# Summing the experts of a mixture on VectorE, between the steps of a scan

## Chip, cores and metric

The kernel runs on the 8 cores of one Trainium2 chip. Each core takes two of the 16 sequences and repeats all weights, so no core waits for another. The time is that of the slowest core, in microseconds on the device. Engines are TensorE (PE, its weight loads PEld), VectorE (DVE), ScalarE (ACT), GpSimd (POOL) and SyncE (SP).

## What is computed

The model has two layers, each of which mixes a branch of attention with a gate. The change lies in the first layer alone: a delta-rule attention and a mixture of eight experts with a shared ninth.

```python
xn = _layernorm(x, axis=-1)
s = _L0_attn_ref(xn, ...)          # states M run through the chunks of 64 tokens; a scan
g = _silu(_L0_ffn_ref(xn, ...))    # the mixture
x = x + s * g
...
# the mixture, for each token
cw = zeros((T, E)).at[arange(T)[:, None], idx].set(weights)   # two of eight experts have a weight
act = silu(einsum('th,ehf->tef', x, W1) + b1)
y = einsum('tef,efh->teh', act, W2) + b2
out = einsum('te,teh->th', cw, y)
out = out + 0.1 * (silu(x @ Ws1 + bs1) @ Ws2 + bs2)
```

All nine hidden layers are computed for all tokens, and the weights `cw` (zero for the experts that a token does not use, 0.1 for the shared one) are applied to the results.

## The kernel before

Everything that matters here is in one function, `inputs_and_experts`, the first stage of the program; the stages behind it begin after a barrier of all engines. The order of each engine's work is written by hand, in one block per engine, and semaphores connect the blocks.

**The experts.** 1024 tokens of a core are taken in 4 groups of 256, and each group passes through 9 experts: 36 turns, `turns[i] = (g, x)`. On TensorE a turn is `hidden(i)` (L578, 12 products of 256 columns, into banks 0 to 3) and `down(i)` (L591, 16 matmul instructions in the trace, into bank 4 or 5 by turns). TensorE's list runs `hidden(i + 1)`, `down(i)`, `hidden(i + 2)`, and so on; ahead of `down(33)` stands `chunk_scores` (L148, L151), work for the next stage. ScalarE applies silu to the hidden layer (`activate`, L449, four instructions), and scales the result of the turn before by the expert's weight, from PSUM into the buffer `ys` (`scale`, L459, two instructions of 128x128 with a weight per partition). GpSimd then adds `ys` to the running sum `acc` (L536, one instruction of 128x256). The first add of a group takes as its other operand the bias term, which TensorE computes from the weights and the experts' second biases (L649), and which ScalarE copies to `gate` (`take_late`, L437). After nine turns ScalarE applies silu to `acc` (`gate`, L465).

The waits between these: `down(i)` waits for `y_scaled` of turn i - 2, since both use one bank; `scale(i)` waits for the add of turn i - 2, as `ys` has two buffers; each add waits for the add before.

**The scan.** VectorE meanwhile runs `C1` = 32 steps of the recurrence over each half chunk (L377 to L397). A step is five operations for each of two groups of heads, ten instructions in turn: L386 multiplies the state by the keys (128x256), L388 reduces, L390 adds the value (128x16), L392 forms the outer product, L395 adds it to the state. Each waits for the one before of its own group of heads only. After the scan VectorE multiplies the two half chunks (L404 to L412), the states make a round trip through memory (SP, L279 and L281), seven steps over the chunks follow (L420, L423), then the first softmax difference of the next stage (L160), and the barrier.

**GpSimd's other work** stands among its adds: the low part of the last chunk of first-layer weights (`w1_low(2)`, L104, behind the add of turn 1), the low parts of three raw weights of the next layer (L104, behind the adds of turns 6, 8 and 10; ScalarE makes the high parts in turns 5, 7 and 9), tables of cosines and sines (L552, behind turn 11), and four spreads of keys (L120, two behind turn 20 and two behind turn 24). SP loads the raw weights (L273) once `w1_low` of the last chunk is done.

Of the kernel before, what the change touches and what calls it, by code (L numbers as in the profile page):

```python
# [10 lines left out]
ALU = mybir.AluOpType  # L11
ACT = mybir.ActivationFunctionType
# [4 lines left out]
P = 128  # L17
D = 128
T = 512
NB = 2  # L20
# [6 lines left out]
R0 = 2 * DH0  # L27
# [3 lines left out]
HPG = H0 // HG  # L31
GW = HPG * DH0
SUB = 2
C1 = C0 // SUB
# [8 lines left out]
GT = 2  # L43
GC = GT * P
# [154 lines left out]
def inputs_and_experts(nc, m, d):  # L199
    seqs = range(NB)  # L200
    ring = 4
    with stage(nc, "x_loaded", "wa_loaded", "wb_loaded", "w1_even", "w1_odd", "w2_loaded0", "w2_loaded1", "w2_loaded2", "raw_loaded",
               "tables_loaded", "var_ready", "rstd_ready", "half_ready", "ksum_ready", "knorm_ready", "spread_v", "dve_chain", "xn_ready",
               "in_psum", "taken", "late_in_psum", "late_taken", "x_high", "x_low", "kn_ready", "logit_ready", "exp_ready", "cw_ready",
               "sigmoid_ready", "rate_ready", "scan_in_psum", "scan_ready", "vtok_ready", "w1_high", "w1_low", "w_high", "w_low",
               "scan_even", "scan_odd", "hidden_done", "act_ready", "y_done", "y_scaled", "y_added", "gate_ready", "tables_ready", "kbd_ready", "chunks_ready", "m_stored", "steps_in"
               ) as (block, z):

        outputs = [(what, i, n) for what in ("xnT", "q", "kvg") for i in seqs for n in (range(NT) if what == "kvg" else (0,))]
# [7 lines left out]
        def wait_taken(e, what, i, n=0):  # L217
            if (what, i) in late:
                e.wait_ge(z["late_taken"], late[what, i] + 1)
            else:  # L220
                e.wait_ge(z["taken"], place[what, i, n] + 1)
# [7 lines left out]
        turns = [(g, x) for g in range(GROUPS) for x in range(NE)]  # L229
# [3 lines left out]
        def group(buf, g):  # L233
            return buf[:, g * GC:(g + 1) * GC]
# [51 lines left out]
        def _(e):  # L286
# [86 lines left out]
            def of_halves(name, h, t):  # L373

                return m[name][:].rearrange("p (s t w) -> p s t w", s=SUB, t=C1)[:, :, t, h * DH0:(h + 1) * DH0]

            for t in range(C1):  # L377
                for op in range(5):
                    for h in range(HPG):
                        if count[h]:  # L380
                            e.wait_ge(ends[h], count[h])
                        M, W = state("mem", h), state("mtmp", h)
                        M3, W3 = (a.rearrange("p (s d e) -> p s d e", s=SUB, d=R0) for a in (M, W))
                        u = m["mu"][:, h * SUB * R0:(h + 1) * SUB * R0].rearrange("p (s d) -> p s d", s=SUB)
                        if op == 0:
                            ins = e.tensor_tensor(W3, M3, of_halves("kac", h, t).unsqueeze(2).broadcast_to(shape), ALU.mult)  # L386
                        elif op == 1:
                            ins = e.tensor_reduce(u, W3, AX.X, ALU.add)  # L388
                        elif op == 2:
                            ins = e.tensor_tensor(u[:, :, 0:DH0], of_halves("vb", h, t), u[:, :, 0:DH0], ALU.add)  # L390
                        elif op == 3:
                            ins = e.tensor_tensor(W3, u.unsqueeze(3).broadcast_to(shape),  # L392
                                                  of_halves("kc", h, t).unsqueeze(2).broadcast_to(shape), ALU.mult)
                        else:
                            ins = e.tensor_tensor(M, M, W, ALU.add)  # L395
                        ins.then_inc(ends[h], 1)
                        count[h] += 1  # L397

            e.wait_ge(z["w_low"], len(raws))
            for h in range(HPG):  # L400
# [29 lines left out]
        def _(e):  # L430
# [18 lines left out]
                    e.activation(m["hact"][:, i % 2, f, :], m["bank"][:, 2 * (i % 2) + f // 2, (f % 2) * GC:(f % 2 + 1) * GC],  # L449
                                 ACT.Silu, bias=m["b1"][:, x * NF + f:x * NF + f + 1]).then_inc(z["act_ready"], 1)  # L450

            def scale(i):

                g, x = turns[i]
                e.wait_ge(z["y_done"], i + 1)
                if i >= 2:
                    e.wait_ge(z["y_added"], i - 1)
                for n in range(GT):
                    ins = e.activation(m["ys"][:, i % 2, n * P:(n + 1) * P], m["bank"][:, 4 + i % 2, n * P:(n + 1) * P], ACT.Copy,  # L459
                                       scale=m["cw"][:, g * GT + n, x:x + 1])  # L460
                ins.then_inc(z["y_scaled"], 1)

            def gate(g):
                e.wait_ge(z["y_added"], NE * (g + 1))
                e.activation(group(m["gate"], g), m["acc"][:], ACT.Silu).then_inc(z["gate_ready"], 1)  # L465
# [19 lines left out]
            for i in range(len(turns)):  # L485
                activate(i)
                if i == 0:
                    for s in seqs:
                        take_late(m["k4T"][:, s], "kT", s)
                if i == 1:  # L490

                    e.wait_ge(z["x_low"], 1)
                    for s in seqs:
                        take_late(m["cwT"][:, s], "cwT", s, slice(0, NE))

                    e.wait_ge(z["spread_v"], 16 * 4 * NB)
                    for s in seqs:
                        take_late(m["gate"][:, s * T:(s + 1) * T], "bias", s)
                if i == LAST_W1:
                    w1_high(last_chunk)  # L500
                if i >= NE and turns[i][1] == 1:
                    gate(turns[i][0] - 1)
                if i >= 1:
                    scale(i - 1)
                if i in RAW_TURNS:
                    src, name = raws[RAW_TURNS.index(i)]
                    e.wait_ge(z["raw_loaded"], 16 * len(raws))
                    e.activation(m[name + "H"][:], src, ACT.Copy).then_inc(z["w_high"], 1)
            scale(len(turns) - 1)
            gate(GROUPS - 1)  # L510

        @block.gpsimd
        def _(e):
# [11 lines left out]
            split(e, m["xH"][:], m["xL"][:], m["xnT"][:].rearrange("p i t -> p (i t)")).then_inc(z["x_low"], 1)  # L525
            w1_low(0)
            w1_low(1)
            for i, (g, x) in enumerate(turns):
                if x == 0:
                    if g:  # L530
                        e.wait_ge(z["gate_ready"], g)
                    wait_taken(e, "bias", NB - 1)
                else:
                    e.wait_ge(z["y_added"], i)
                e.wait_ge(z["y_scaled"], i + 1)
                e.tensor_tensor(m["acc"][:], group(m["gate"], g) if x == 0 else m["acc"][:], m["ys"][:, i % 2, :], ALU.add  # L536
                                ).then_inc(z["y_added"], 1)
                if i == LAST_W1 - 1:
                    w1_low(last_chunk)
                if i - 1 in RAW_TURNS:  # L540
# [22 lines left out]
        def _(e):  # L563
# [18 lines left out]
            def down(i):  # L582
                g, x = turns[i]
                if g == 0 and x % W1_CHUNK == 0:
                    e.wait_ge(z[f"w2_loaded{x // W1_CHUNK}"], 16)
                e.wait_ge(z["act_ready"], NF * (i + 1))
                if i >= 2:
                    e.wait_ge(z["y_scaled"], i - 1)
                for n in range(GT):
                    for f in range(NF):  # L590
                        ins = e.matmul(m["bank"][:, 4 + i % 2, n * P:(n + 1) * P],  # L591
                                       m["hact"][:, i % 2, f, n * P:(n + 1) * P], m["w2"][:, x, f, :],
                                       start=(f == 0), stop=(f == NF - 1))
                ins.then_inc(z["y_done"], 1)
# [1178 lines left out]
def program(nc, d, out):  # L1773
    m = dict(d=d, out_d=out)
# [19 lines left out]
    with ExitStack() as ctx:  # L1794
# [23 lines left out]
        with ExitStack() as first:  # L1818
# [1 line left out]
            sb(first, F32, ("w2", NE, NF, D), ("b1", NE * NF), ("cw", TT, NE), ("alpha", HPG), ("beta", HPG),  # L1820
               ("kc", C0 * GW), ("kac", C0 * GW), ("vb", C0 * GW), ("w1_raw", 2, W1_CHUNK, F0), ("lower", E, E), ("wqT0", D), ("wkvg", 2 * D + E), ("b2e", D),
               ("knorm", NB, NT, H0), ("lg", NB, NT, E), ("pr", NB, NT, E), ("r4", NB, NT),
               ("acc", GC), ("ys", 2, GC), ("mu", HPG * SUB * R0))
            carve("late", ("xnT", NB, T), ("kvg", NB, NT, 2 * D + E), ("kn", NB, NT, D))
            carve("late", ("kbd", 2, 2, H0 * C0))
            carve("late", ("xnT", NB, T), ("cosc", 2, NT, DH2), ("sinc", 2, NT, DH2), ("scale2", DEPTH, 2, DH2), ("scale2r", DEPTH, 2, DH2))
# [127 lines left out]
```

## Time and profile before

| | us |
|---|---|
| time, median of 3 runs | 659.89 (659.67 to 664.17) |
| profiled execution, span of the slowest core | 655.0 (cores 651.1 to 655.0) |
| TensorE busy | 526.9 (80%) |
| VectorE busy | 494.6 (76%) |
| ScalarE busy | 347.5 (53%) |
| GpSimd busy | 248.3 (38%) |
| the 72 scaling copies, ScalarE, L459 | 22.7 in all, 369 ns each |
| the 32 adds into `acc` that read `acc`, GpSimd, L536 | 28.0 in all, 876 ns each |

The span runs from the first to the last instruction of a core; the time of a run includes what lies around it. A time of its own for the profiled execution is not recorded, so the difference of 4.9 us between the median and its span stands for what lies around. The first stage takes the first 193 us of the span. Of a timeline, each row is one instruction or several alike (x2), with its start, its length, and in brackets how long its engine sat idle before and what ended that. "Releaser" names are inferred from semaphores.

### The profile page before, as it was taken

The page shows a single profiled execution, that of the slowest core. Times are in us where ns is not written, and L with a number is a line of the kernel's source. Part 1 is how long each engine was busy: PE and PEld are TensorE (multiplying, and loading weights), DVE is VectorE, ACT ScalarE, POOL GpSimd, SP SyncE. Part 2 cuts the span into 40 slices and gives each one's busy share as a digit, 9 for nine tenths or more (in the row PEclk, how much of TensorE's full clock was granted, in tenths as well). Part 3 has the DMA queues.
Part 4 walks back from the last instruction along what each step waited for, and adds up shares of the span by engine and source line. Part 5 has one row for each costly group of instructions (what it writes and reads, how often), then busy time and mean ns, then how long its engine had stood idle before and what let it go on. Part 6 is the DMA issues. An engine that isn't in the chain of part 4 may idle for free. (4 is left out here: it accounts for less than half of the span.)

```text
span 655.0 us, 12274 instructions; the slowest of 8 cores (651.1 to 655.0 us)
## 1 busy us (share of the span) xinstructions
PE 526.9 (80%) x4704; PEld 415.7 (63%) x4704; DVE 494.6 (76%) x890; ACT 347.5 (53%) x829; POOL 248.3 (38%) x165
## 2 busy tenths in 40 slices
PE   8669899999118868588989988748788989987855
PEld 7669899998104546365667666637565767665654
DVE  3999999999478778978789856244978788866233
ACT  4536766665113445555677756324555777655402
POOL 3304582541219544434555501042545555401021
PEclk9869899999659977988999999958989999999968
DMA  7682000000211000000000000020100000000001
GB/s 211 154 280 98 3 1 2 1 2 2 66 32 48 1 1 9 18 18 17 18 17 18 19 9 2 7 74 1 26 16 19 17 17 18 18 10 1 6 3 33
DMA packets 15447, 21.45 MB, mean 33 GB/s; under 512 B 5013, under 2 KB 10654, under 8 KB 15262
## 3 DMA queue, kind: packets, MB, share of 16 engines
q1 hardware_dynamic: 15390, 20.67, 11.4%
q8 instruction: 38, 0.62, 0.4%
q14 instruction: 19, 0.16, 0.1%
HBM read 14.45 MB, written 0.66 MB: 23 GB/s over the span
## 5 line engine op out<-in xcount | busy, mean ns | idle before, releaser
L1353 ACT ACTIVATE early<-bank,nmax 128x512 f32<-128x512 f32 (+3 forms) x128 | 66.1, 525 | 98.2 <-PE bank L1002 61.1
L1497 DVE TENSOR_REDUCE nmax<-bank 128x2 f32<-128x1024 f32 (+1 forms) x64 | 51.2, 821 | 39.0 <-PE bank L1169 39.0
L721 POOL TENSOR_TENSOR work<-work,sint 128x512 f32<-128x512 f32 x28 | 37.4, 1353 | 107.8 <-ACT work L706 105.5
L591 PE MATMUL bank<-w,turned 128*128 128x128 f32 x576 | 73.7, 284 | 2.9 <-issue 2.9
L591 PEld LDWEIGHTS bank<-w,turned 128*128 128x128 f32 x576 | 70.8, 200 | 4.1 <-issue 3.1
L449 ACT ACTIVATE turned<-bank,b 128x256 f32<-128x256 f32 x144 | 56.5, 479 | 22.0 <-PE bank L578 22.0
L112 POOL TENSOR_TENSOR nrm<-nrm,minus_half 128x16 f32<-128x16 f32 x16 | 58.8, 3675 | 3.5 <-DVE nrm L730 2.2
L536 POOL TENSOR_TENSOR acc<-acc,ys 128x256 f32<-128x256 f32 x32 | 28.0, 876 | 57.4 <-ACT ys L459 57.1
L1166 PE MATMUL bank<-qH,kH 64*128 64x512 f32 (+3 forms) x128 | 27.2, 421 | 28.1 <-DVE kL L105 14.1
L1451 POOL TENSOR_TENSOR early<-v,rsum 128x512 f32<-128x512 f32 x16 | 27.2, 1700 | 52.0 <-DVE rsum L1504 52.0
L578 PE MATMUL bank<-xH,w1H 128*128 128x256 f32 x144 | 43.8, 304 | 1.3 <-POOL w1L L104 1.3
L1002 PE MATMUL bank<-early 128*64 128x512 f32 (+3 forms) x256 | 44.6, 471 | 0.0
L120 POOL TENSOR_TENSOR late<-early,headsel 128x1024 f32<-128x1024 f32 x16 | 32.6, 2066 | 26.2 <-POOLq L91 25.1
L1166 PEld LDWEIGHTS bank<-qH,kH 64*128 64x128 f32 x128 | 12.3, 189 | 45.1 <-ACT early L1353 24.1
L578 PE MATMUL bank<-xH,w1L 128*128 128x256 f32 x144 | 40.7, 282 | 0.0
L578 PE MATMUL bank<-xL,w1H 128*128 128x256 f32 x144 | 40.6, 282 | 0.0
L386 DVE TENSOR_TENSOR s<-turned,kac 128x256 f32<-128x256 f32 x64 | 39.9, 664 | 0.0
L112 POOL TENSOR_TENSOR r<-r,minus_half 128x4 f32<-128x4 f32 x6 | 6.1, 1014 | 69.3 <-DVE r L1058 62.9
L395 DVE TENSOR_TENSOR turned<-turned,s 128x256 f32<-128x256 f32 x64 | 30.7, 520 | 0.0
L392 DVE TENSOR_TENSOR s<-mu,kc 128x256 f32<-128x256 f32 x64 | 29.2, 497 | 0.0
L1535 DVE TENSOR_TENSOR work<-work,nrm 128x1024 f32<-128x1024 f32 x16 | 28.3, 1768 | 1.0 <-POOL nrm L112 0.6
L459 ACT ACTIVATE ys<-bank,cw 128x128 f32<-128x128 f32 x72 | 22.7, 369 | 11.5 <-PE bank L591 11.5
(268 smaller groups left out, 1530.2 us busy)
## 6 DMA issues: line engine op xcount, KB each, us to landing
v2s<-v SPq DMA_DIRECT2D x30, 130.0 KB, 2.3
w_raw<-in_w SPq DMA_DIRECT2D x3, 768.0 KB, 7.1
w<-in_w SPq DMA_DIRECT2D x3, 768.0 KB, 8.5
early<-early SPq DMA_DIRECT2D x8, 128.0 KB, 2.9
w_raw<-m_scr SPq DMA_DIRECT2D x1, 1024.0 KB, 8.4
wqkv_raw<-in_wqkv SPq DMA_DIRECT2D x1, 768.0 KB, 4.8
turned<-in_wqkv SPq DMA_DIRECT2D x1, 768.0 KB, 4.2
x<-in_x SPq DMA_DIRECT2D x2, 256.0 KB, 3.9
```

The lines of the kernel that those rows point to most:

```text
L112: return e.tensor_tensor(a, a, exponent, ALU.pow)
L120: ins = e.tensor_tensor(m["kbd"][:, t % 2, c, :].rearrange("p (h j) -> p h j", h=H0), k.unsqueeze(1).broadcast_to((P, H0, C0)), m["headsel ...
L386: ins = e.tensor_tensor(W3, M3, of_halves("kac", h, t).unsqueeze(2).broadcast_to(shape), ALU.mult)
L395: ins = e.tensor_tensor(M, M, W, ALU.add)
L449: e.activation(m["hact"][:, i % 2, f, :], m["bank"][:, 2 * (i % 2) + f // 2, (f % 2) * GC:(f % 2 + 1) * GC], ACT.Silu, bias=m["b1"][:, x * ...
L578: ins = e.matmul(m["bank"][:, 2 * (i % 2) + f // 2, (f % 2) * GC:(f % 2 + 1) * GC], w[:, x, f * P:(f + 1) * P], group(t, g), start=(j == 0 ...
L591: ins = e.matmul(m["bank"][:, 4 + i % 2, n * P:(n + 1) * P], m["hact"][:, i % 2, f, n * P:(n + 1) * P], m["w2"][:, x, f, :], start=(f == 0 ...
L721: return e.tensor_tensor(o[:, :, :, a:a + half], r[:, :, :, half - a:2 * half - a], m["sint"][:, l, :, t % NT, a:a + half].unsqueeze(2).br ...
L1002: ins = e.matmul(m["bank"][h * DH1:(h + 1) * DH1, KEY_BANK, k * P:T], m["vs1"][:, k, h * DH1:(h + 1) * DH1], m["p1"][:, h, KOFF[k]:KOFF[k] ...
L1166: e.matmul(m["bank"][:, FS + h, AT[k]:AT[k] + KLEN[k]], kk[rows, k * P:(k + 1) * P], qq[rows, k * P:T], start=(i == 0), stop=True, skip_gr ...
L1353: ins = e.activation(m["p1"][:, h, KOFF[k]:KOFF[k] + KLEN[k]], m["bank"][:, FS + h, AT[k]:AT[k] + KLEN[k]], ACT.Exp, bias=m["nmax"][:, p % ...
L1497: ins = e.tensor_reduce(m["nmax"][:, p % 2, k, :], m["bank"][:, FS:FS + 2, AT[k]:AT[k] + KLEN[k]], AX.X, ALU.max, negate=True)
```

## The change

The scaled copy and the add become one operation on VectorE. A new function `weighted_sum(i)` issues two `scalar_tensor_tensor` instructions (128x128 each): result of turn i in PSUM, times the expert's weight per partition, plus `acc` (for the first turn of a group, plus the bias term in `gate`). Ahead of scan step t stands `weighted_sum(t - 1)`; the sums of turns 31 to 35 stand behind the scan. Each waits for the down product of its turn and for the sum before; the first of a group waits for the bias term, and from the second group on for the gate of the group before. `scale` on ScalarE, the adds on GpSimd, the buffer `ys` and the semaphore `y_scaled` go. `down(i)` now waits for the sum of turn i - 2.

```diff
@@ block.vector, the scan
+            def weighted_sum(i):
+                g, x = turns[i]
+                if x == 0:
+                    if g:
+                        e.wait_ge(z["gate_ready"], g)
+                    wait_taken(e, "bias", NB - 1)
+                else:
+                    e.wait_ge(z["y_added"], i)
+                e.wait_ge(z["y_done"], i + 1)
+                before = group(m["gate"], g) if x == 0 else m["acc"][:]
+                for n in range(GT):
+                    at = slice(n * P, (n + 1) * P)
+                    ins = e.scalar_tensor_tensor(m["acc"][:, at], m["bank"][:, 4 + i % 2, at], m["cw"][:, g * GT + n, x:x + 1],
+                                                 before[:, at], ALU.mult, ALU.add)
+                ins.then_inc(z["y_added"], 1)
+
             for t in range(C1):
+                if t:
+                    weighted_sum(t - 1)
                 for op in range(5):
...
+            for i in range(C1 - 1, len(turns)):
+                weighted_sum(i)
+
             e.wait_ge(z["w_low"], len(raws))
@@ block.scalar
-            def scale(i):
-
-                g, x = turns[i]
-                e.wait_ge(z["y_done"], i + 1)
-                if i >= 2:
-                    e.wait_ge(z["y_added"], i - 1)
-                for n in range(GT):
-                    ins = e.activation(m["ys"][:, i % 2, n * P:(n + 1) * P], m["bank"][:, 4 + i % 2, n * P:(n + 1) * P], ACT.Copy,
-                                       scale=m["cw"][:, g * GT + n, x:x + 1])
-                ins.then_inc(z["y_scaled"], 1)
...
-                if i >= 1:
-                    scale(i - 1)
...
-            scale(len(turns) - 1)
             gate(GROUPS - 1)
@@ block.gpsimd
-            for i, (g, x) in enumerate(turns):
-                if x == 0:
-                    if g:
-                        e.wait_ge(z["gate_ready"], g)
-                    wait_taken(e, "bias", NB - 1)
-                else:
-                    e.wait_ge(z["y_added"], i)
-                e.wait_ge(z["y_scaled"], i + 1)
-                e.tensor_tensor(m["acc"][:], group(m["gate"], g) if x == 0 else m["acc"][:], m["ys"][:, i % 2, :], ALU.add
-                                ).then_inc(z["y_added"], 1)
+            for i in range(len(turns)):
                 if i == LAST_W1 - 1:
                     w1_low(last_chunk)
@@ block.tensor, down(i)
                 if i >= 2:
-                    e.wait_ge(z["y_scaled"], i - 1)
+                    e.wait_ge(z["y_added"], i - 1)
```

On VectorE, the first scan step ends with L395 and the second begins with L386 (`turned` is the state, `s` a product). Before:

```order
L395 TENSOR_TENSOR turned<-turned,s 128x256 [waits scan_even]
L395 TENSOR_TENSOR turned<-turned,s 128x256 [waits scan_odd]
L386 TENSOR_TENSOR s<-turned,kac 128x256 [waits scan_even]
L386 TENSOR_TENSOR s<-turned,kac 128x256 [waits scan_odd]
L388 TENSOR_REDUCE mu<-s 128x32 [waits scan_even]
```

In the changed kernel, where these lines are L413, L404 and L406 and the bias term lies in `early`:

```order
L413 TENSOR_TENSOR turned<-turned,s 128x256 [waits scan_even]
L413 TENSOR_TENSOR turned<-turned,s 128x256 [waits scan_odd]
L389 SCALAR_TENSOR_TENSOR acc<-bank,cw,early 128x128 [waits y_done,late_taken]
L389 SCALAR_TENSOR_TENSOR acc<-bank,cw,early 128x128
L404 TENSOR_TENSOR s<-turned,kac 128x256 [waits scan_even]
L404 TENSOR_TENSOR s<-turned,kac 128x256 [waits scan_odd]
```

Two instructions now stand between any two steps, and the first of them waits for another engine, with the rest of the scan behind it.

At the end of VectorE's scan the last sum within it and the five behind it stand like this in the changed kernel (the last step's ten instructions left out at the dots; L425 is the former L404):

```order
L389 SCALAR_TENSOR_TENSOR acc<-bank,cw,acc 128x128 [waits y_done,y_added]
L389 SCALAR_TENSOR_TENSOR acc<-bank,cw,acc 128x128
...
L413 TENSOR_TENSOR turned<-turned,s 128x256 [waits scan_even]
L413 TENSOR_TENSOR turned<-turned,s 128x256 [waits scan_odd]
L389 SCALAR_TENSOR_TENSOR acc<-bank,cw,acc 128x128 [waits y_done,y_added]
L389 SCALAR_TENSOR_TENSOR acc<-bank,cw,acc 128x128
...
L425 TENSOR_TENSOR w_raw<-turned 128x1024 [waits scan_even,w_low]
L425 TENSOR_TENSOR w_raw<-turned 128x1024 [waits scan_odd]
```

Before, the product of the half chunks followed the last step directly; now ten sums' instructions, each pair with a wait for its turn's down product, stand in between.

GpSimd's list, from the splits of the first-layer weights (`w1L`) to those of the raw weights. Rows with - stand only in the kernel before, rows with + only in the changed one:

```order
-L104 TENSOR_TENSOR w1L<-w_raw,w1H 128x1536 x2
-L536 TENSOR_TENSOR acc<-early,ys 128x256
-L536 TENSOR_TENSOR acc<-acc,ys 128x256
-L104 TENSOR_TENSOR w1L<-w_raw,w1H 128x1536
-L536 TENSOR_TENSOR acc<-acc,ys 128x256 x5
+L104 TENSOR_TENSOR w1L<-w_raw,w1H 128x1536 x3
 L104 TENSOR_TENSOR wq1L<-w_raw,wq1H 128x1024
-L536 TENSOR_TENSOR acc<-acc,ys 128x256 x2
 L104 TENSOR_TENSOR wk1L<-w_raw,wk1H 128x1024
-L536 TENSOR_TENSOR acc<-early,ys 128x256
-L536 TENSOR_TENSOR acc<-acc,ys 128x256
 L104 TENSOR_TENSOR wv1L<-w_raw,wv1H 128x1024
```

The splits, and the tables and keys behind them, no longer stand behind adds; what they still wait for is their own data.

## Rows read from the trace of the kernel before

**Rows 1.** busy time by stretches, with pieces in brackets; PE, PEld, DVE, ACT, POOL, clock, DMA

```profile
80.00:100.00 20.00, 20.00 (x178) 20.00 (x176) 20.00 (x37) 14.06 (x40) 15.78 (x17) 1.00 0.01 2
```

**Rows 2.** timeline of TensorE, late in the stage: start us, us, engine, line, operation

```profile
143.35 1.95 PE L591 MATMUL bank<-w,turned 128*128 128x128 f32 x16
145.05 0.36 PE L578 MATMUL bank<-xH,w1H 128*128 128x256 f32 x1
146.57 1.95 PE L591 MATMUL bank<-w,turned 128*128 128x128 f32 x16
...
156.23 0.61 PE L148 MATMUL bank<-causal,identb 128*128 128x512 bf16 x2
158.63 2.05 PE L591 MATMUL bank<-w,turned 128*128 128x128 f32 x16
161.95 3.87 PE L591 MATMUL bank<-w,turned 128*128 128x128 f32 x32
```

**Rows 3.** timeline at the stage's end, and line L404 (ns: least/median/most)

```profile
163.67 4.45 DVE L404 TENSOR_TENSOR w_raw<-turned 128x1024 f32<-128x1024 f32 x2
170.53 0.29 DVE L412 TENSOR_TENSOR s<-s,turned 128x128 f32<-128x128 f32 x1
182.02 0.68 DVE L420 TENSOR_TENSOR w_raw<-starts,w_raw 128x128 f32<-128x128 f32 x2 [11.20 <-DMA w_raw<-m_scr]
L404 DVE TENSOR_TENSOR w_raw<-turned x2: 2009/2263/2517, 163.7 to 165.6; 128x1024 f32<-128x1024 f32 x2
193.75 1.28 ACT L859 ACT_TABLE_LOAD   x1 [24.59 <-PEq L91]
```

**Rows 4.** timeline of VectorE, the scan's first steps

```profile
38.19 0.77 DVE L386 TENSOR_TENSOR s<-turned,kac 128x256 f32<-128x256 f32 x2
41.07 0.75 DVE L386 TENSOR_TENSOR s<-turned,kac 128x256 f32<-128x256 f32 x2
49.70 1.29 DVE L386 TENSOR_TENSOR s<-turned,kac 128x256 f32<-128x256 f32 x2
```

**Rows 5.** timeline of GpSimd, in the scan

```profile
53.75 3.67 POOL L104 TENSOR_TENSOR w1L<-w_raw,w1H 128x1536 fp32r<-128x1536 f32 x1
72.75 2.56 POOL L104 TENSOR_TENSOR wq1L<-w_raw,wq1H 128x1024 fp32r<-128x1024 f32 x1
81.75 0.91 POOL L536 TENSOR_TENSOR acc<-early,ys 128x256 f32<-128x256 f32 x1
118.02 4.12 POOL L120 TENSOR_TENSOR late<-early,headsel 128x1024 f32<-128x1024 f32 x2
```

**Rows 6.** timeline of VectorE beside that work

```profile
53.12 4.59 DVE L386 TENSOR_TENSOR s<-turned,kac 128x256 f32<-128x256 f32 x2
81.99 0.73 DVE L388 TENSOR_REDUCE mu<-s 128x32 f32<-128x256 f32 x2
90.89 1.83 DVE L386 TENSOR_TENSOR s<-turned,kac 128x256 f32<-128x256 f32 x2
```

**Rows 7.** VectorE's groups by line and shape: xcount, busy us, mean ns

```profile
L105 DVE SCALAR_TENSOR_TENSOR qL<-bank,bqk,qH 128x512 fp32r<-128x512 f32 x16 | 11.9, 742 | 3.3 <-ACT qH L1341 3.3
L1546 DVE TENSOR_TENSOR early<-bank,rden 128x512 f32<-128x512 f32 x16 | 11.1, 692 | 0.6
L1721 DVE SCALAR_TENSOR_TENSOR work<-bank,b,work 128x512 f32<-128x512 f32 x12 | 9.0, 751 | 11.9 <-ACT work L1671 7.1 <-PE bank L1636 4.8
L922 DVE TENSOR_TENSOR o<-o,bank 128x128 f32<-128x128 f32 x8 | 2.3, 287 | 0.3
```

**Rows 8.** chain of waits, in order of time: start us, us, what

```profile
485.01 0.66 DVE qL L105
485.67 0.67 DVE kL L105
```

**Rows 9.** timeline of ScalarE, its second copy of the bias term

```profile
48.39 0.60 ACT L437 ACTIVATE early<-bank 128x512 f32<-128x512 f32 x1 [0.24 <-PE bank L649]
```

**Rows 10.** timeline of TensorE, after its idle time

```profile
67.59 3.65 PE L591 MATMUL bank<-w,turned 128*128 128x128 f32 x16 [2.95 <-issue]
```

More of the change, by code:

```diff
@@ L205, in inputs_and_experts @@
                "sigmoid_ready", "rate_ready", "scan_in_psum", "scan_ready", "vtok_ready", "w1_high", "w1_low", "w_high", "w_low",
-               "scan_even", "scan_odd", "hidden_done", "act_ready", "y_done", "y_scaled", "y_added", "gate_ready", "tables_ready", "kbd_ready", "chunks_ready", "m_stored", "steps_in"
+               "scan_even", "scan_odd", "hidden_done", "act_ready", "y_done", "y_added", "gate_ready", "tables_ready", "kbd_ready", "chunks_ready", "m_stored", "steps_in"
                ) as (block, z):
@@ L1822, in program @@
                ("knorm", NB, NT, H0), ("lg", NB, NT, E), ("pr", NB, NT, E), ("r4", NB, NT),
-               ("acc", GC), ("ys", 2, GC), ("mu", HPG * SUB * R0))
+               ("acc", GC), ("mu", HPG * SUB * R0))
             carve("late", ("xnT", NB, T), ("kvg", NB, NT, 2 * D + E), ("kn", NB, NT, D))
```

## Prediction

> **What bounds the kernel now.** I read the busy time by stretches first, then VectorE's timeline through the first stage, then TensorE's and GpSimd's beside it. From 80 to 100 us TensorE and VectorE both work without a gap, at a granted clock of 1.00, while ScalarE has 14.06 us of work in 20 [rows 1]. So two streams run side by side: the 36 expert turns on TensorE, and the scan of 32 steps on VectorE. They end almost together: the last expert products end at 161.95 + 3.87 = 165.8 [rows 2], and the scan ends at 163.67, where the first product of chunk halves (L404) starts [rows 3]. But only VectorE's stream goes on from there. L404 to L412 end at 170.8, a round trip through memory ends at 182.0, the seven chunk steps follow, and no engine starts the next stage before 193.75; ScalarE has then waited 24.59 us for it [rows 3]. Thus what moves the start of L404 moves the end of the kernel, one for one.
>
> A turn of TensorE takes 146.57 - 143.35 = 3.22 us: 1.70 for the down products (L591), 1.52 for the hidden ones (L578) [rows 2]. An undisturbed scan step takes (49.70 - 38.19) / 4 = 2.88 us [rows 4]; 32 of them are 92.1. The scan lasts 163.67 - 38.19 = 125.5. The other 33.4 us are no waits, as VectorE is busy all along; its instructions become longer. Where GpSimd splits a weight chunk for 3.67 us from 53.75 [rows 5], the two multiplications that start at 53.12 take 4.59 instead of 0.75 [rows 4, 6]. A reduction is not held: at 81.99 two take 0.73 under a GpSimd add that runs from 81.75 to 82.66 [rows 5, 6].
>
> **What is removed.** (1) ScalarE's scaling, 72 copies. ScalarE has slack [rows 1] and nothing on the path waits for it beyond what then waits for VectorE, so it is worth nothing. (2) The 36 adds on GpSimd, and with them their part of the 33.4 us. The rows look as if one two-input operation of VectorE lasts as long as the GpSimd operation beside it, so each costs its own length less the 0.33 us that VectorE needs anyway. What stays on GpSimd would then cost: the split of the last w1 chunk 3.67 - 0.33 = 3.3; three splits of raw weights (2.56 each, [rows 5]) 6.7; four key spreads (4.12 for two, [rows 5]) 4 x 1.73 = 6.9; eight table products, of which two together stretch a pair to 1.83 [rows 6], 0.54 each, and one of the eight falls beside a reduction, 3.8. That is 20.7, say 20.9 with the small ones. The adds have the rest: **-12.5**. Bounds: an add that meets a multiplication costs 1.29 - 0.75 = 0.54 [rows 4], one beside a reduction nothing; 34 adds in the scan give 0 to 18, and the sum above can be wrong by some 3. The last adds also slow L404, whose two products take 2.01 and 2.52 us [rows 3]: **-0.5**, the difference.
>
> **What is added.** 72 scalar_tensor_tensor instructions on VectorE, 128x128, from PSUM, with a scalar per partition; two to a turn. The nearest rows: 287 ns for a 128x128 operation on PSUM without such a scalar, 692 ns for 128x512 without and 751 with it [rows 7]: 287 + 59 = 0.346 us alone. Back to back two such instructions of 742 ns [rows 7] start 0.66 apart [rows 8], so 0.08 overlaps, and one costs 0.265, a sum 0.53. Lower bound: two 128x256 operations take 0.67 from start to start [rows 4], so halves of them 0.2 each, 0.40 a sum; upper bound: no overlap, 0.69. I take 0.53, since the rows with the same operation have it. 31 sums stand within the scan: **+16.4** (12.4 to 21.4).
>
> The Trainium skill says, in VectorE: DVE Perf Modes, section The DRAIN you can't avoid, that the next operation does not start until the pipe is empty. By that a sum would cost 0.69 and the term 21.4; the starts 0.66 us apart of operations that last 0.742 speak against it here.
>
> **What waits.** VectorE now takes turn i between steps i and i+1, in order. Behind a sum that waits stand all later scan steps; for the sum wait TensorE's down products two turns on (the same bank), and ScalarE's gate.
>
> The first sum needs the bias term, of which ScalarE's second copy ends at 48.39 + 0.60 = 49.0 [rows 9]. VectorE reaches it after one step, at 41.07 [rows 4]. Nothing on that route gets earlier: **+7.9** of waiting, where three steps run today.
>
> After that VectorE sets the pace: 2.88 + 0.53 = 3.41 us a turn against 3.22 on TensorE, and GpSimd's holds on top. The scan thus ends at 49.0 + 31 x 2.88 + 16.4 + 20.9 = 175.6. The holds keep their number but move: GpSimd no longer waits for scaled copies, its list runs through without gaps, and its splits, tables and keys come earlier. The raw weights load once the last split is done, so SP's loads get earlier too, and TensorE's idle time of 2.95 us before 67.59 [rows 10] can go. That earns nothing while TensorE waits for VectorE.
>
> The tail is new. TensorE may not be more than two turns ahead, so when sum 30 ends, 2.88 us before the scan's end, it still has to do: down 32 (1.70), hidden 34 (1.52), the chunk scores (158.63 - 156.23 = 2.40), down 33 with hidden 35 (161.95 - 158.63 = 3.32), down 34 and 35 (3.87) [rows 2]. That is 12.8; with 0.1 until the last sum starts and its 0.53, 13.5 us, of which the last step covers 2.88: **+10.6** after the scan, the last five sums within it. Today this work is done beside the scan.
>
> **Sum.** 7.9 + 16.4 - 12.5 + 10.6 = +22.4 us for the start of L404 (186.1), -0.5 behind it: +21.9. The span goes from 655.0 to 676.9. The median shown is 659.9, 4.9 above the span of the profiled execution; with the same surroundings that is **681.8**.
>
> **Rivals.**
> *Sums that do not overlap.* Each costs 0.69: 5.0 more, 686.8. For it: after a turn two instructions touch the same buffer as the turn before. Against: rows 8. Chance 0.07.
> *TensorE loses its clock.* While GpSimd's splits, tables and keys hold VectorE, TensorE waits some microseconds a turn. After an idle 2.95 us its 16 products took 3.65 instead of 1.95 [rows 2, 10], at the level of 1.2 GHz rather than 2.4. If that met the path three times, 3 x 1.7 = 5.1: 686.9. For it: the rows; against it: TensorE is a turn ahead of VectorE, and where it waits VectorE is the slower by more than 1.7. Chance 0.08.
> *GpSimd's work slips out of VectorE's way.* Freed of the adds, it could fall into VectorE's own waits, and a sum from PSUM may run beside it as the reductions do. If all 20.9 us of holds went, the time would be 681.8 - 20.9 = 660.9; it is within 1% once 15.3 of them go. Against it: the first split needs a copy that ScalarE's list puts behind the second bias copy and the third turn's activations, so the wait until 49.0 is over before GpSimd can start, and at the tail it has long finished. It cannot be much faster than before either: TensorE's own stream, without its idle 2.95, ends at 165.8 - 2.95 + 0.6 = 163.5 with the last sum, where L404 starts today; with the -0.5, 659.2. Chance 0.07, with most of it near 1% or below.
> That the sums do not stand between the steps is excluded by the order.
>
> **How the numbers follow.** The forecast as such has 0.78. Its own uncertainty is the sum's cost (-4.0 to +5.0), the adds' part (about 3 either way) and holds that miss (to -4): 671 to 690, and both slower rivals lie within it. What is left out is mostly the third rival. A measurement of this kernel tells some 1% from no change, 653.3 to 666.5. Faster would need L404 before 157, which TensorE's stream forbids unless I misread it: 0.02. Within 1%: 0.05. Slower: 0.93.
>
> **What would show it.** In the changed kernel's trace: VectorE idle for about 7.9 us before its first sum, released by ScalarE; no scaled copies and no adds; pairs of sums 0.5 us long; late steps 3.4 us apart; GpSimd's splits, tables and keys in one run with VectorE's multiplications stretched beside them by about 21 us in all; VectorE waiting for TensorE between its last sums; L404's successor at about 186, and the stages behind it as long as before. I am wrong if that product starts before 171, or if the difference lies in later stages.

## The result, and the profile after

| | before | after |
|---|---|---|
| median, us | 659.67 (658.66 to 664.17, 5 runs) | 689.0 (685.85 to 690.91, 5 runs) |
| profiled execution, longest span | 655.0 | 684.7 |
| TensorE / VectorE busy | 526.9 / 494.6 | 547.5 / 498.1 |
| ScalarE / GpSimd busy | 347.5 / 248.3 | 326.7 / 217.3 |

The ratio after to before is 1.042, with an interval of 1.037 to 1.047: slower, as forecast, and about 7 us more than forecast. (This ratio and those below leave out the few runs in which one half of the chip, cores 0 to 3 or 4 to 7, took over 1% longer than the other at a lower clock; the medians keep them.) The loss lies where it was looked for, ahead of the product of half chunks (L425, before L404). But it isn't the same on all cores. The spans and mean granted clocks of the cores in the changed kernel's profiled execution:

```profile
core 0: 676.0 us, clock 0.905
core 1: 677.5 us, clock 0.905
core 2: 684.7 us, clock 0.870
core 3: 683.0 us, clock 0.876
core 4: 673.4 us, clock 0.907
```

Cores 5 to 7 took 676.8, 673.0 and 676.7. So six cores lie at 673 to 677.5, where 676.9 was forecast for the span, and two, at a lower clock, set the time. The busy time by stretches from 120 to 140 us (columns as in [rows 1]), on core 1:

```profile
120.00:140.00 20.00, 20.00 (x171) 19.62 (x171) 20.00 (x73) 10.07 (x27) 0.00 (x0) 1.00 0.00 1
```

and on core 2:

```profile
120.00:140.00 20.00, 20.00 (x152) 20.00 (x151) 18.74 (x64) 9.03 (x24) 0.00 (x0) 0.81 0.00 1
```

Core 2's TensorE was granted 0.81 of its 2.4 GHz, and kept that to the end of the scan while it never fell idle. There VectorE is the engine with gaps.

VectorE's timeline on core 1, start of the scan and tail (L413 and L404 belong to a scan step, L389 is the new sum):

```profile
48.66 0.61 DVE L389 SCALAR_TENSOR_TENSOR acc<-bank,cw,early 128x128 f32<-128x128 f32 x2 [8.04 <-ACT early L458]
51.39 4.03 DVE L413 TENSOR_TENSOR turned<-turned,s 128x256 f32<-128x256 f32 x2
...
165.63 0.60 DVE L389 SCALAR_TENSOR_TENSOR acc<-bank,cw,acc 128x128 f32<-128x128 f32 x2
169.03 0.60 DVE L389 SCALAR_TENSOR_TENSOR acc<-bank,cw,acc 128x128 f32<-128x128 f32 x2
172.42 1.25 DVE L389 SCALAR_TENSOR_TENSOR acc<-bank,cw,acc 128x128 f32<-128x128 f32 x4
177.63 0.61 DVE L389 SCALAR_TENSOR_TENSOR acc<-bank,cw,acc 128x128 f32<-128x128 f32 x2 [3.96 <-PE bank L589]
180.85 0.61 DVE L389 SCALAR_TENSOR_TENSOR acc<-bank,cw,acc 128x128 f32<-128x128 f32 x2 [2.61 <-PE bank L589]
182.77 0.61 DVE L389 SCALAR_TENSOR_TENSOR acc<-bank,cw,acc 128x128 f32<-128x128 f32 x2 [1.31 <-PE bank L589]
183.29 3.88 DVE L425 TENSOR_TENSOR w_raw<-turned 128x1024 f32<-128x1024 f32 x2
```

Here is each piece of the change: 8.04 us of waiting for the bias term; sums 3.40 apart (169.03 - 165.63) with no wait between them; and a tail of 183.29 - 172.42 = 10.9 in which VectorE waits for TensorE. (The 4.03 at 51.39 is an addition of the scan, held beside GpSimd's split of the last weight chunk, 3.60 us from 51.53.) L425 starts some 20 us later than L404 did on that core [rows 3].

The same engine on core 2, from the middle of the scan on:

```profile
117.85 0.60 DVE L389 SCALAR_TENSOR_TENSOR acc<-bank,cw,acc 128x128 f32<-128x128 f32 x2
121.50 0.61 DVE L389 SCALAR_TENSOR_TENSOR acc<-bank,cw,acc 128x128 f32<-128x128 f32 x2 [0.18 <-PE bank L589]
...
173.77 0.61 DVE L389 SCALAR_TENSOR_TENSOR acc<-bank,cw,acc 128x128 f32<-128x128 f32 x2 [0.25 <-PE bank L589]
177.50 0.61 DVE L389 SCALAR_TENSOR_TENSOR acc<-bank,cw,acc 128x128 f32<-128x128 f32 x2 [0.25 <-PE bank L589]
181.24 0.61 DVE L389 SCALAR_TENSOR_TENSOR acc<-bank,cw,acc 128x128 f32<-128x128 f32 x2 [3.12 <-PE bank L589]
188.00 0.61 DVE L389 SCALAR_TENSOR_TENSOR acc<-bank,cw,acc 128x128 f32<-128x128 f32 x2 [6.15 <-PE bank L589]
191.73 0.61 DVE L389 SCALAR_TENSOR_TENSOR acc<-bank,cw,acc 128x128 f32<-128x128 f32 x2 [3.12 <-PE bank L589]
193.86 0.61 DVE L389 SCALAR_TENSOR_TENSOR acc<-bank,cw,acc 128x128 f32<-128x128 f32 x2 [1.52 <-PE bank L589]
194.39 3.88 DVE L425 TENSOR_TENSOR w_raw<-turned 128x1024 f32<-128x1024 f32 x2
```

Up to 117.85 it keeps step with core 1. From 121.50 on each sum waits a quarter of a microsecond for its products, and the sums are 3.73 apart. TensorE's timeline on core 2 has the same pace, 3.73 us a turn against 3.22 in [rows 2]:

```profile
171.36 2.31 PE L589 MATMUL bank<-w,turned 128*128 128x128 f32 x16
175.09 2.31 PE L589 MATMUL bank<-w,turned 128*128 128x128 f32 x16
```

The scan ends 4.8 us later than on core 1 (177.25 to 172.42) and the tail takes 17.1 instead of 10.9: together the 11.1 by which L425 is late (194.39 to 183.29). The tail is longer not by the clock alone: at its start TensorE has no lead left there. Turn 31's products end at 175.09 + 2.31 = 177.40, 0.1 before their sum; on core 1 they end at 168.40, 4.0 before it.

### The profile page after: what moved, and what is told of

Its sections match the earlier page's. It is cut to its first block and busy times, and to the rows that moved or that the text cites. A ratio compares the mean times of both kernels' runs of the same rounds, so it can differ in the third digit from the quotient of the medians.

```text
span 684.7 us, 12181 instructions; the slowest of 8 cores (673.0 to 684.7 us)
## 1 busy us (share of the span) xinstructions
PE 547.5 (80%) x4681; PEld 436.5 (64%) x4704; DVE 498.1 (73%) x962; ACT 326.7 (48%) x757; POOL 217.3 (32%) x129
## 3 DMA queue, kind: packets, MB, share of 16 engines
q1 hardware_dynamic: 15390, 20.67, 11.1%
## 5 line engine op out<-in xcount | busy, mean ns | idle before, releaser
L589 PE MATMUL bank<-w,turned 128*128 128x128 f32 x576 | 87.3, 318 | 9.2 <-DVE acc L389 9.2
L589 PEld LDWEIGHTS bank<-w,turned 128*128 128x128 f32 x576 | 83.4, 231 | 11.2 <-issue 7.9
L1164 PE MATMUL bank<-qH,kH 64*128 64x512 f32 (+3 forms) x128 | 27.2, 421 | 28.2 <-DVE kL L105 14.1
L576 PE MATMUL bank<-xH,w1H 128*128 128x256 f32 x144 | 47.9, 333 | 0.5 <-ACT late L454 0.5
L576 PE MATMUL bank<-xH,w1L 128*128 128x256 f32 x144 | 44.1, 307 | 0.0
L576 PE MATMUL bank<-xL,w1H 128*128 128x256 f32 x144 | 44.1, 307 | 0.0
L576 PEld LDWEIGHTS bank<-xH,w1H 128*128 128x128 f32 x144 | 32.4, 225 | 1.0 <-ACT late L454 0.9
L576 PEld LDWEIGHTS bank<-xH,w1L 128*128 128x128 f32 x144 | 32.2, 224 | 0.0
L389 DVE SCALAR_TENSOR_TENSOR acc<-bank,cw,acc 128x128 f32<-128x128 f32 x64 | 19.4, 345 | 17.3 <-PE bank L589 17.3
L576 PEld LDWEIGHTS bank<-xL,w1H 128*128 128x128 f32 x144 | 31.9, 222 | 0.0
L413 DVE TENSOR_TENSOR turned<-turned,s 128x256 f32<-128x256 f32 x64 | 31.1, 528 | 0.0
L404 DVE TENSOR_TENSOR s<-turned,kac 128x256 f32<-128x256 f32 x64 | 29.5, 502 | 0.0
```

The costliest lines, as they stand in the source:

```text
L576: ins = e.matmul(m["bank"][:, 2 * (i % 2) + f // 2, (f % 2) * GC:(f % 2 + 1) * GC], w[:, x, f * P:(f + 1) * P], group(t, g), start=(j == 0 ...
L589: ins = e.matmul(m["bank"][:, 4 + i % 2, n * P:(n + 1) * P], m["hact"][:, i % 2, f, n * P:(n + 1) * P], m["w2"][:, x, f, :], start=(f == 0 ...
L1164: e.matmul(m["bank"][:, FS + h, AT[k]:AT[k] + KLEN[k]], kk[rows, k * P:(k + 1) * P], qq[rows, k * P:T], start=(i == 0), stop=True, skip_gr ...
```

## Experiments

Each ran beside the kernel before on the same chip. Its median there was 659.54 for the first four, 658.56 for the next three and 660.05 for the last.

### GpSimd's adds, almost taken away

One more line of the edit, not shown, sets `acc` to zero ahead of all turns.

```diff
-    e.tensor_tensor(m["acc"][:], group(m["gate"], g) if x == 0 else m["acc"][:], m["ys"][:, i % 2, :], ALU.add
+    e.tensor_tensor(m["acc"][:, 0:8], group(m["gate"], g)[:, 0:8] if x == 0 else m["acc"][:, 0:8], m["ys"][:, i % 2, 0:8], ALU.add
```

> The kernel before, with GpSimd's 36 adds cut to the first 8 of their 256 columns (the other columns of the experts' sum are left out). Theory: the adds hold VectorE's multiplications for 12.5 us in the scan, so the first product after the scan (L404, at 163.7) starts near 151 and the kernel takes about 647. Rival: GpSimd's other work takes the place of the adds, or the scan is held by the number of GpSimd's operations and not by their length; then L404 starts after 160 and the time stays above 655.

645.44 us, ratio 0.980 (0.976 to 0.983): 13.5 less by the ratio, 14.1 by the medians. Line L404 on core 2 of this kernel:

```profile
L404 DVE TENSOR_TENSOR w_raw<-turned x2: 2021/2061/2101, 149.7 to 151.7; 128x1024 f32<-128x1024 f32 x2
```

On that core it started at 163.1 in the kernel before. So the adds cost the scan about 13 us, though they are 36 small instructions on an engine that is busy for 38% of the span. The term of -12.5 stands.

### The last sums, moved out of the tail

```diff
-            for i in range(C1 - 1, len(turns)):
-                weighted_sum(i)
 ...
                             ).then_inc(z["chunks_ready"], 1)
+            for i in range(C1 - 1, len(turns)):
+                weighted_sum(i)
```

> The changed kernel, with the sums of turns 31 to 35 moved behind the last instruction ahead of the round trip through memory. Theory: the wait for TensorE at the end of the scan, 7.9 us, and the five sums, 2.6, leave the path and fit under the round trip (VectorE idle 10.4 us there); L425 starts near 173 in place of 183 on cores at full clock, and the kernel takes about 10 us less than the changed one, 677 to 679. On cores where TensorE is granted 0.81 in this stage the gain is larger: L425 near 181 in place of 194. Rival: the tail only moves, as the round trip is too short for it; then the seven chunk steps start later than 11 us behind L412, and less than 5 us are gained.

669.51 us, ratio 1.015 (1.014 to 1.017). L422 (the former L404) starts at 171.4 to 174.9, as expected; on core 0:

```profile
171.38 3.97 DVE L422 TENSOR_TENSOR w_raw<-turned 128x1024 f32<-128x1024 f32 x2
```

The time fell by 19.5 where 10 to 12 were expected. Cores 6 and 7, which were at 0.81 in the stage, start at 174.8 and 174.9 (about 181 was expected), 2 to 3.5 us behind the others and not 11: the longer tail, 6.3 of the 11.1, is gone. Their sums also wait later; on core 6 the first wait for products stands at 149.00, not 121.50:

```profile
145.27 0.61 DVE L389 SCALAR_TENSOR_TENSOR acc<-bank,cw,acc 128x128 f32<-128x128 f32 x2
149.00 0.61 DVE L389 SCALAR_TENSOR_TENSOR acc<-bank,cw,acc 128x128 f32<-128x128 f32 x2 [0.25 <-PE bank L589]
```

The edit doesn't touch that part of the scan. The two traces differ in TensorE's lead over VectorE, which is read under "The pace" below.

### The first sum, moved behind four steps

```diff
+            DUE = {4: (0,), 5: (1, 2), 6: (3,), 7: (4,), 8: (5,), 9: (6, 7), 10: (8,), 11: (9,), 12: (10, 11)}
             for t in range(C1):
-                if t:
-                    weighted_sum(t - 1)
+                for i in DUE.get(t, (t - 1,) if t > 12 else ()):
+                    weighted_sum(i)
```

> The changed kernel, with the first sum ahead of step 4 in place of step 1, and three places with two sums between steps that bring the others back to their places by step 13. Theory: VectorE's wait of 7.9 us before the first sum goes, and TensorE is ahead enough where two sums stand together; L425 starts near 175 in place of 183 and the kernel takes 8 us less than the changed one, 679 to 681. Rival: TensorE may be two turns ahead at most, so each pair of sums waits for it and the wait only moves; then L425 starts at 181 or later.

685.89 us, ratio 1.040 (1.037 to 1.042): 3 us less, where 8 to 10 were expected. Line L426 (the former L404) on core 0, at 1.00:

```profile
L426 DVE TENSOR_TENSOR w_raw<-turned x2: 1977/1978/1979, 175.3 to 177.2; 128x1024 f32<-128x1024 f32 x2
```

and on core 4, at 0.81:

```profile
L426 DVE TENSOR_TENSOR w_raw<-turned x2: 1977/1978/1978, 191.2 to 193.1; 128x1024 f32<-128x1024 f32 x2
```

On the four cores at 1.00 (0, 1, 6 and 7) the start comes 6.1 to 7.9 us earlier than in the changed kernel, so there most of the 7.9 is saved; on 1 and 7 two early sums still waited 0.2 to 0.5. On the four at 0.81 the sums wait for TensorE from some 101 to 107 us on, not from 121.50, and the start is at 188.4 to 191.2, where the two such cores of the changed kernel had 194.3 and 194.4: VectorE meets the slower engine sooner and waits. These cores set the time.

### Both moves

The two edits above together.

> The changed kernel with both: the late first sum and the last five sums behind the scan's products. Theory: the two add up, 18 us off, L425 near 165 on cores at full clock, where the kernel before has 163.7; the time within 1% of the kernel before, 660 to 664, and what is left of the difference is the sums' 16.4 less the adds' 12.5. Rival: without its waits VectorE is held up by TensorE's pace of 3.22 us a turn, or more where the clock is 0.81; then L425 starts after 170.

663.8 us, ratio 1.007 (1.004 to 1.009); in the profiled execution no core was at 0.81, and L423 starts at 164.4 to 166.3. So 25 of the 29 us lost are the two waits and what a slow TensorE adds. The bare exchange of adds for sums costs 4 us at most: the four runs in which no core's mean clock was below 0.9 took 661.1 to 663.0, against 659.5.

### A shorter turn on TensorE

```diff
-                    for j, (w, t) in enumerate(((m["w1H"], m["xH"]), (m["w1L"], m["xH"]), (m["w1H"], m["xL"]))):
+                    for j, (w, t) in enumerate(((m["w1H"], m["xH"]), (m["w1L"], m["xH"]))):
```

> The changed kernel without the third of the hidden layer's three partial products (the low part of the activations), so that a turn on TensorE has 24 products in place of 28. It asks whether cores that are granted 0.81 set the changed kernel's time only through TensorE's pace in the scan. At 1.00 a turn would go from 3.22 to 2.71 us, at 0.81 from 3.73 to about 3.14: both shorter than VectorE's 3.41. Theory (the sums tie the scan to TensorE, and at 0.81 TensorE's turn is the longer one): with the shorter turn VectorE sets the pace on every core, whatever its clock; the tail gets 1.0 shorter (two hidden turns of 0.51 less), so L425 starts at 181 to 182.5 on cores at 1.00 and within 3 us of that on cores at 0.81; time 679 to 683 against 689.0 of the changed kernel. Rival (a low clock costs the core in another way, in other stages or by slower VectorE work): cores at 0.81 still start L425 some 8 us or more behind the others, and the time is 686 or above, as long as any core is at 0.81.

678.34 us, ratio 1.031 (1.029 to 1.034), 0.7 below the theory's range and far from the rival's 686. Cores 0 and 1 were at 0.81 in the stage. Line L425 on core 0:

```profile
L425 DVE TENSOR_TENSOR w_raw<-turned x2: 1977/1977/1977, 183.6 to 185.5; 128x1024 f32<-128x1024 f32 x2
```

and on core 3, at 1.00:

```profile
L425 DVE TENSOR_TENSOR w_raw<-turned x2: 1981/1982/1983, 179.7 to 181.6; 128x1024 f32<-128x1024 f32 x2
```

The cores at 0.81 are 3.9 behind the earliest and 0.7 behind core 6, not 11. With TensorE's turn below VectorE's 3.40, no sum between the first and the tail waits on core 0, and the low clock costs the tail alone. Behind the start of L425 cores 0 and 1 take 492.0 and 492.6 us, the others 488.9 to 495.1. So in this kernel the low clock acts through TensorE's pace in the first stage, and no later stage suffers from it.

### GpSimd's tables and keys, moved out of the scan

In the kernel before, the tables and key spreads stand behind the add of turn 32:

```diff
-                if i == RAW_TURNS[-1] + 2:
+                if i == 32:
+                    e.wait_ge(z["chunks_ready"], 1)
 ...
-                if i in KEY_TURNS:
 ...
-                    spread_keys(e, m, KEY_TURNS.index(i)).then_inc(z["kbd_ready"], 1)
+                    for k in range(2):
+                        spread_keys(e, m, k).then_inc(z["kbd_ready"], 1)
```

> The kernel before, with GpSimd's tables and key spreads moved out of the scan, behind the last states of the half chunks (into the round trip through memory); the chunk scores on TensorE, which need the keys, go behind its last expert products. It asks whether GpSimd's two-input operations cost VectorE's scan what the prediction put down for them: tables 3.8 and keys 6.9. Theory: the scan's end comes 10.7 us earlier, L404 at about 152.5 instead of 163. The moved work takes about 14 us (6 for the tables, 7.9 for the keys) where the round trip has about 11, so up to 4 us of it may hold the seven chunk steps behind: time 649 to 653 against 659.5. Rival (the holds belong to the adds and splits alone, or GpSimd's own work then holds the next stage's start by as much): L404 at 158 or later, or L404 early and the time 656 or above.

653.9 us, ratio 0.993 (0.990 to 0.995), 1 above the range. L404 starts at 149.6 to 153.2: the 10.7 are there. GpSimd's keys on core 1 last until 172.6,

```profile
164.94 7.63 POOL L120 TENSOR_TENSOR late<-early,headsel 128x1024 f32<-128x1024 f32 x4
```

and hold the first two of the seven chunk steps on VectorE:

```profile
168.75 4.07 DVE L420 TENSOR_TENSOR w_raw<-starts,w_raw 128x128 f32<-128x128 f32 x2 [9.85 <-DMA w_raw<-m_scr]
173.30 1.22 DVE L420 TENSOR_TENSOR w_raw<-starts,w_raw 128x128 f32<-128x128 f32 x2
```

where such a pair takes 0.68 in [rows 3]: 3.9 us are given back. On the other cores at 1.00 it is 2.7 to 3.9; on cores 2 and 3, which were at 0.81 in the stage, 8.4. There TensorE's turns, and with them the adds ahead of the moved work, come later, and the keys (176.13 to 184.08 on core 2) fall on the later chunk steps:

```profile
176.72 3.57 DVE L420 TENSOR_TENSOR w_raw<-starts,w_raw 128x128 f32<-128x128 f32 x2
180.78 3.55 DVE L420 TENSOR_TENSOR w_raw<-starts,w_raw 128x128 f32<-128x128 f32 x2
```

Core 2 was the longest of that execution, 653.1; the six at 1.00 took 645.7 to 652.3.

### Both waits and GpSimd's work moved

The edits of "Both moves" and of the last section together; GpSimd's moved work stands behind turn 35 of its list here.

> The changed kernel with its first sum ahead of step 4, the last five sums behind the scan's products (both as in the run with both moves, 663.8 us), and GpSimd's tables and key spreads moved into the round trip as well. Theory: the same holds go, 10.7 us less on L404's successor, which starts at about 154.5 instead of 165, and the time is 652 to 657, with up to 4 us given back at the chunk steps, where the last sums now stand too. TensorE needs 3.22 us a turn at 1.00 and VectorE 3.41 without holds, so on a core at 0.81 (3.73 a turn) most of the gain is lost: there L404's successor starts at 162 or later, and if such cores are among the eight the time is 660 to 664. Rival (the sums on VectorE hide the holds, or the holds move to other operations): it stays at 662 to 666 with all cores at 1.00.

658.92 us, ratio 1.000 (0.997 to 1.004). Line L423 on core 0, at 1.00, and then on core 4, at 0.81:

```profile
L423 DVE TENSOR_TENSOR w_raw<-turned x2: 1986/2014/2041, 156.6 to 158.5; 128x1024 f32<-128x1024 f32 x2
```

```profile
L423 DVE TENSOR_TENSOR w_raw<-turned x2: 2011/2046/2080, 164.8 to 166.8; 128x1024 f32<-128x1024 f32 x2
```

At 1.00 the start is 155.6 to 157.1, 1 to 2.6 later than expected. At 0.81 most of the gain is lost, as the theory had it. Of the eight runs, the five with a pair of cores at a mean clock below 0.9 took 658.7 to 662.0, the others 654.8 to 655.9. The kernel with the adds on GpSimd and the same move (653.9) keeps the gain at the start of L404: its core 2 was at 0.81 and started it at 152.2. It gives back 8.4 at the chunk steps instead, against 2.7 to 3.9 at 1.00, as the last section shows.

### The keys alone, moved

```diff
-                if i in KEY_TURNS:
+                if i == 30:
+                    e.wait_ge(z["chunks_ready"], 1)
```

> The kernel before with the four key spreads of GpSimd alone moved into the round trip through memory (behind the add of turn 30, with a wait for the last states of the half chunks), the tables left where they were; the chunk scores again behind the last expert products. It asks what was given back in the run that moved both: there the moved work took 14 us where the round trip has about 11, and the seven chunk steps behind it were held. Theory: the keys' four holds of 1.73 leave the scan, L404 at 163 - 6.9 = about 156; the keys take 8 us within the round trip and are over before the chunk steps, on cores at 1.00 as on cores at 0.81, so the steps take 8.2 us as before and nothing is given back: 651 to 652.5 against 658.6 to 659.5, that is less time than with both moved, though the scan ends later. Rival (what was given back there comes from the later chunk scores, or from the last adds, which now wait for the keys): 655 or above.

653.54 us, ratio 0.989 (0.986 to 0.993), on another chip than the run before. L404 starts at 155.7 to 158.3, as expected, and on core 0 the first chunk step is hardly held any more (the second and the fifth, with 1.23 and 1.24, still are):

```profile
173.12 0.77 DVE L420 TENSOR_TENSOR w_raw<-starts,w_raw 128x128 f32<-128x128 f32 x2 [9.61 <-DMA w_raw<-m_scr]
```

The gain is 7.1 by the ratio and 6.5 by the medians, 6.9 was expected for the scan; the time is 1 us above the range. Whether this is better than moving both can't be told, as the intervals overlap. Both are faster than the kernel before, and far faster than the changed one. No core was at 0.81 in this profile, so that part of the expectation stays open.

## Why the prediction was right or wrong

**The first wait**, +7.9: 8.04 on core 1, 7.54 on core 2. Right.

**A sum**, 0.53: pairs of 0.60, mean of one 345 ns against the 346 worked out, and the next operation starts 0.52 later. The group of the page of after:

```profile
L389 DVE SCALAR_TENSOR_TENSOR acc<-bank,cw,acc 128x128 f32<-128x128 f32 x64 | 19.4, 345 | 17.3 <-PE bank L589 17.3
```

The rival without overlap, 0.69, is out. The Trainium skill says beside the rule weighed there (VectorE: DVE Perf Modes, section Two Vector instructions with no wait between them) that a held instruction starts only when every earlier VectorE instruction has finished, where held depends on where operands lie. The next operation starts 0.08 before the pair ends (0.52 against 0.60), which agrees that it isn't held in that sense.

**The adds' holds**, -12.5: in the run that took most of the adds away L404 starts 13.4 earlier on core 2, and the time is 13.5 less. Right within the 3 allowed.

**What stays on GpSimd**, 20.9: 172.42 - 48.66 - 31 x 3.40 = 18.4 on core 1. So 2.5 too much, and the sum on cores at 1.00 was too high by that: L425 at 182.6 to 183.3, forecast 186.1. That GpSimd's list would run without gaps was wrong: its splits of raw weights wait 8.71, 4.60 and 5.40 us for ScalarE on core 2. Of the third rival one half was true, that a sum from PSUM may run beside GpSimd's work. GpSimd's timeline on core 2,

```profile
81.84 0.91 POOL L550 TENSOR_TENSOR sint<-late 128x256 f32<-128x256 f32 x1
82.71 0.90 POOL L550 TENSOR_TENSOR cost<-late 128x256 f32<-128x256 f32 x1
```

and VectorE's beside it

```profile
82.08 0.59 DVE L389 SCALAR_TENSOR_TENSOR acc<-bank,cw,acc 128x128 f32<-128x128 f32 x2
82.60 1.29 DVE L404 TENSOR_TENSOR s<-turned,kac 128x256 f32<-128x256 f32 x2
```

show that a sum isn't held, while the multiplication behind it is. The Trainium skill (SBUF — State Buffer, section Who interferes with whom) says that a VectorE instruction with two inputs in SBUF contends with a GpSimd one that reads SBUF, and that one with at most one such input, outside the two-port modes, does not. These rows agree, if the one weight per partition is not counted: a sum reads one of its two tensors from PSUM.

**The tail**, +10.6: 10.9 on core 1; taking it away brought L422 to 171.4 to 172.9 on cores at 1.00, 10.5 to 11.7 earlier. Right on such cores.

**L404 less slowed**, -0.5: 4.45 before, 3.88 after. Right.

**The pace**: this step failed. "After that VectorE sets the pace: 2.88 + 0.53 = 3.41 us a turn against 3.22 on TensorE" was taken from one core at a clock of 1.00, and the rival of the clock knew only short dips to half clock after a wait, "against it: TensorE is a turn ahead of VectorE". The dips did come. TensorE's timeline on core 2, after the longest hold of VectorE:

```profile
98.23 3.75 PE L589 MATMUL bank<-w,turned 128*128 128x128 f32 x16 [5.36 <-DVE acc L389]
104.15 2.31 PE L589 MATMUL bank<-w,turned 128*128 128x128 f32 x16
```

Turn 12 begins 104.15 - 98.23 = 5.92 after turn 11, in place of 3.73. No sum waits at once; until 117.85 the sums stay 3.39 apart. But the dip takes TensorE's lead: turn 12's products end at 106.46, 1.2 before their sum, which starts at 107.67, and at 3.73 a turn against 3.39 the lead shrinks by 0.34 with each turn, until the sum of turn 16 waits at 121.50. On core 6 of the run with the later tail, also at 0.81, the dip fell while VectorE itself was held (its sums of turns 9 and 10 start at 94.67 and 100.95). There turn 12's products,

```profile
101.70 2.40 PE L589 MATMUL bank<-w,turned 128*128 128x128 f32 x16 [1.01 <-ACT turned L470]
```

end at 104.10, 3.6 before their sum at 107.74, and the first wait comes eight turns later, at 149.00. The scan ends at 174.80 there and at 177.25 on core 2. So what met the path was mainly another form than the rival's, a clock of 0.81 that lasts; the dip to half clock made it bite sooner, which is some 2.5 us of the 4.8 by this one pair of traces.

In each of the five runs at least one pair of cores had a mean clock of 0.86 to 0.88, with spans of 679 to 689, while the others had 673 to 677.5. In the profiled execution such a pair was at 0.81 through the scan, where TensorE's turn is 3.73 and the longer one: +11.1 at L425. The kernel before has such cores too, but its scan doesn't depend on them: in 9 of its 20 compared runs beside the first seven experiments a pair had a mean clock of 0.877 to 0.891, with spans of 651.6 to 657.4, no longer than the rest. With the narrow adds cores 4 and 5 were at 0.81, and L404 started there at 150.5 and 148.6, on the others at 148.2 to 150.2. So the low clock isn't new with the change. The change tied the scan to TensorE, two turns at most ahead, and with it the time to the slowest TensorE. Whether it also makes the low clock more frequent isn't shown: a pair had it in 10 of 20 cases after and in 10 of those 80 before, and in none of 40 on the other chip, where the last experiment ran. The Trainium skill tells of a limiter that sets a whole die to 13/16 of the clock (TensorE: Matmul & The Clock Gate, section Seeing it yourself). The 0.81 agrees with that; the whole die does not, as cores 0 and 1, of the same die as 2 and 3, were at 1.00.

**What lies around the span**, 4.9: in the changed kernel's profiled run 686.5 - 684.7 = 1.8. The profiled execution of before was a quick one, and its distance to the median wasn't all surroundings: in its 20 compared runs 2.4 to 2.6 lies around the longest span, in the changed kernel's five 1.8 to 1.9. This hid some 3 us of the step above. All together: 676.9 - 2.8 (L425 earlier at 1.00) + 11.1 - 0.5 (later stages) = 684.7, + 1.8 = 686.5 for that run; the median run, with other cores at the low clock, took 689.0. That this lies within 671 to 690 is in part luck: two terms that were too high, by 2.8 and 3.1, took back about half of the 11.1.

## To carry to other kernels

Before tying two engines that run side by side, compare their paces on every core and at each clock that the records show, not on the profiled core alone: a turn 5% shorter than VectorE's at 1.00 (3.22 against 3.40) was 10% longer at 0.81 (3.73). Ahead of an in-order engine's long stream, put only operations whose inputs are long there, and give work that must drain behind it a place in some later wait. And look for two-input operations of GpSimd beside VectorE's: moving them into a stretch where VectorE waits gained about 1% here, without a change of any arithmetic, though part of it went where the moved work ran past that stretch.

## What was not expected of the hardware

A granted clock of 0.81 that comes in pairs of cores (2 and 3; 4 and 5; 6 and 7; 0 and 1), not on one die as a whole, and lasts through the stage while TensorE stays busy; with it a turn of 28 products takes 3.73 us in place of 3.22. What decides which pair gets it, no run here shows.
